# Reordering the prologue of a gated cross-attention and mixture-of-experts kernel: GpSimd's queue, the loads, the routed weights and the fillers

**Profiler page.** One profiled execution on the slowest core, in us unless ns is written; L12 is line 12 of the kernel. 1 busy time (PEld: TensorE's weight loads), 2 busy tenths in 40 slices (PEclk: granted clock), 3 DMA queues, 4 the chain that ended last, 5 costly groups with the idle time before them and its releaser, 6 DMA issues.

```text
span 95.8 us, 1059 instructions; the slowest of 8 cores (92.9 to 95.8 us)
## 1 busy us (share of the span) xinstructions
PE 82.1 (86%) x323; PEld 58.4 (61%) x323; DVE 57.4 (60%) x135; ACT 42.6 (44%) x61; POOL 33.3 (35%) x51
## 2 busy tenths in 40 slices
PE   6997868950789999999999999999999777777990
PEld 2335647720467997988888885665587444444860
DVE  5206422003722518896990990767889999999651
ACT  3310032200639005746999988957799800000000
POOL 6002600086664400002999508595222222220000
PEclk9999555579555555599999999999999999999999
DMA  0889999999993000000298004164956555664003
GB/s 15 160 258 272 271 303 287 302 370 323 295 261 114 0 0 3 0 0 0 29 330 298 7 3 176 43 219 157 322 181 219 219 219 221 243 241 171 0 0 110
DMA packets 5477, 15.91 MB, mean 166 GB/s; under 512 B 864, under 2 KB 1376, under 8 KB 5472
## 3 DMA queue, kind: packets, MB, share of 16 engines
q0 software_dynamic: 2880, 10.09, 31.7%
q1 hardware_dynamic: 2304, 5.29, 18.4%
q10 hardware_dynamic: 288, 0.46, 1.8%
HBM read 9.29 MB, written 0.26 MB: 100 GB/s over the span
## 4 chain that ended last, share of the span: by engine, by line
PE 50%; DMA 16%; DVE 16%; issue 7%; POOL 5%; ACT 3%; SPq 0%; DVEq 0%; POOLq 0%; ACTq 0%
PE banks L848 10%; DMA up_hi<-in_up 10%; PE banks L854 9%; PE banks L849 9%; DVE g_lo L630 8%; DMA x_s<-in_x_tok 6%; PE banks L880 5%; PE banks L822 4%; DVE own L623 3%; PE banks L871 2%; PE banks L892 2%; PE banks L900 2%; POOL up_lo L325 1%; PE banks L811 1%; POOL up_hi L383 1%
## 5 line engine op out<-in xcount | busy, mean ns | idle before, releaser
L325 POOL TENSOR_TENSOR up_lo<-up_raw,up_hi 128x512 fp32r<-128x512 f32 (+1 forms) x7 | 9.9, 1434 | 21.9 <-DVE vw L709 11.8
L848 PE MATMUL banks<-x_hi,up_hi 128*128 128x512 f32 x34 | 16.4, 482 | 0.6 <-ACT x_hi L471 0.6
L623 DVE TENSOR_TENSOR own<-own,banks 128x1024 f32<-128x1024 f32 x11 | 13.1, 1214 | 5.0 <-ACT own L491 5.0
L487 ACT ACTIVATE own<-banks 128x1024 f32<-128x1024 f32 x13 | 13.1, 1037 | 6.2 <-PE banks L854 6.1
L849 PE MATMUL banks<-x_hi,up_lo 128*128 128x512 f32 x34 | 14.3, 422 | 0.0
L854 PE MATMUL banks<-x_lo,up_hi 128*128 128x512 f32 x34 | 14.3, 427 | 0.0
L491 ACT ACTIVATE own<-own 128x1024 f32<-128x1024 f32 x13 | 13.5, 1062 | 0.0
L892 PE MATMUL banks<-g_lo,dn_hi 128*128 128x512 f32 x24 | 8.3, 426 | 3.6 <-DVE g_lo L630 3.6
L630 DVE TENSOR_TENSOR g_lo<-own,g_hi 128x1024 fp32r<-128x1024 f32 x8 | 9.9, 1250 | 0.0
L888 PE MATMUL banks<-g_hi,dn_hi 128*128 128x512 f32 x24 | 9.9, 412 | 0.0
L889 PE MATMUL banks<-g_hi,dn_lo 128*128 128x512 f32 x24 | 9.5, 397 | 0.0
(11 more groups left out here) (152 smaller groups left out, 122.0 us busy)
## 6 DMA issues: line engine op xcount, KB each, us to landing
g_hi<-own POOLq DMA_DIRECT2D x8, 512.0 KB, 2.9
dn_raw<-in_dn SPq DMA_DIRECT2D x4, 512.0 KB, 14.4
g_hi<-up_raw POOLq DMA_DIRECT2D x4, 512.0 KB, 2.9
dn_hi<-in_dn POOLq DMA_DIRECT2D x3, 512.0 KB, 5.1
up_raw<-in_up SPq DMA_DIRECT2D x2, 512.0 KB, 7.9
up_hi<-in_up POOLq DMA_DIRECT2D x2, 512.0 KB, 6.8
up_raw<-in_up SPq DMA_DIRECT2D x1, 640.0 KB, 10.0
up_hi<-in_up POOLq DMA_DIRECT2D x1, 640.0 KB, 6.8
```

The lines of the kernel that those rows point to most:

```text
L325: eng.tensor_tensor(up_lo[:, UP_PIECES[p], :], up_raw[:, UP_PIECES[p], :], up_hi[:, UP_PIECES[p], :].bitcast(F32), ALU.subtract).then_inc( ...
L487: act.activation(act_t[j], h_ps[SLOT_OF[j]], ACT.Relu).then_inc(s_relu, 1)
L623: dve.tensor_tensor(act_t[j], act_t[j], weight.unsqueeze(1).to_broadcast([P, PAIR, NTOK]), ALU.mult).then_inc(s_g[j], PAIR)
L848: pe.matmul(h, up_hi[:, i, :], x_hi[:], start=True, stop=False)
```

**Timings so far.**

| | value |
|---|---|
| time, median of 3 runs | 97.15 us (96.3 to 97.24) |
| span of the profiled execution, slowest core (core 0) | 95.8 us |
| spans of the eight cores | 92.9 to 95.8 us |
| busy: TensorE / VectorE / ScalarE / GpSimd | 82.1 / 57.4 / 42.6 / 33.3 us |
| first expert up product starts | 28.85 us |
| routed weights transposed on TensorE | 52.26 us |
| last subtraction of an activation's low part | 87.86 us |

**Task.**

```python
x = x + tanh(g_xattn) * xattn(layernorm(x), ctx, ctx)
x = x + tanh(g_ffn)  * ffn(layernorm(x))

def xattn(query, key, value):            # one 8-wide head, tiled 16 times
    q = query @ Wq + bq; k = key @ Wk + bk; v = value @ Wv + bv
    s = q @ k.T / sqrt(128)
    s = (s - mean(s)) / (std(s, ddof=1) + 1e-8)      # the sigma of the change
    a = softmax(s + where(mask, -1e-32, 0))
    return tile(a @ v, 16) @ Wout + bout

def ffn(x):                              # 64 experts of width 64, 8 chosen; a shared part of 256
    score = sigmoid(x @ router_w.T)
    tidx = top8 of (score + bias) within the best 4 of 8 groups
    combine[t, tidx] = 2.5 * score[t, tidx] / sum
    routed = sum_e combine[:, e] * (relu(x @ up[e])**2 @ down[e])
    return routed + relu(x @ shared_up)**2 @ shared_down
```

**Patch.** GpSimd issues three high-part loads of the up weights ahead of sigma, and does the first low part and the loads of chunks 3 and 4 behind it. It no longer waits for the context before the first of these. x goes first on SyncE's load queue, and the small parameters and the context go first on ScalarE's. SyncE no longer waits for the context before the up weights, but waits for the up weights' fourth chunk before it issues the down weights. The routed weights are transposed behind pair 6, not 9. One later low part on GpSimd waits for the first weighted activation, not for the combine weights. Of the fillers only the first 8 stay; 7 are left out.

```diff
-ROUTED_WEIGHTS = 9
+ROUTED_WEIGHTS = 6
-WARM = [8, 6, 1, 0, 0]
+WARM = [8, 0, 0, 0, 0]
@@ sync
-            for dst, src, s in ((pa_s, pa, l_pa), (x_s, x_tok, l_x), (xT, xT_in, l_xT), (mask_u8, mask, l_mask)):
+            for dst, src, s in ((x_s, x_tok, l_x), (xT, xT_in, l_xT), (mask_u8, mask, l_mask)):
                 sp.dma_start(dst[:], src).then_inc(s, 16)
 
-            sp.wait_ge(l_ctx, 16)
             for c, units in enumerate(UP_CHUNKS):
                 sp.dma_start(up_raw[:, units, :], up[:, units, :]).then_inc(l_up[c], 16)
+            sp.wait_ge(l_up[3], 16)
             for c, units in enumerate(DN_CHUNKS):
@@ gpsimd
-            pool.wait_ge(l_ctx, 16)
-            up_high(0)
-            up_high(1)
-            up_low(pool, 0)
-            up_high(2)
-            up_high(3)
+            for c in range(3):
+                up_high(c)
 
             pool.wait_ge(s_var, 1)
             pool.tensor_tensor(sigma[:], var_s[:], pos_half[:], ALU.pow).then_inc(s_sigma, 1)
 
             pool.wait_ge(s_rz, 1)
+            up_high(3)
             up_high(4)
-            for p in range(1, UP_LO_EARLY):
+            for p in range(UP_LO_EARLY):
                 up_low(pool, p)
@@
-            pool.wait_ge(s_comb, NT)
+            pool.wait_ge(s_g[0], PAIR)
             up_low(pool, UP_LO_EARLY + 1)
@@ scalar
-            for dst, src, s in ((ctxT, ctxT_in, l_ctx), (pb_s, pb, l_pb)):
+            for dst, src, s in ((pa_s, pa, l_pa), (ctxT, ctxT_in, l_ctx), (pb_s, pb, l_pb)):
                 act.dma_start(dst[:], src).then_inc(s, 16)
```

**Forecast.** Before the experts, the prediction took a chain through GpSimd's program order, with sigma late, as the bound; the clock came second. It summed 97.15 - 3.9 (wait) - 4 (clock) to about 89.5 us, range 86.5 to 94.0.

**Outcome.** Run time went down by 7.0%.

The kernel now takes 90.16 us (median of 4 runs, 89.89 to 90.71), where the kernel before took 96.97 us beside it. The ratio is 0.930, with a 95% interval of 0.923 to 0.936: 7% faster. The ratios here leave out runs in which the cores of one die were behind the others at a lower granted clock. In the profiled execution the slowest core is core 6, with 88.3 us, where it had been core 0 with 95.8 us.

The account below looks back on a forecast made before the run.

Parts of the forecast that it names:

- the case for which I had forecast 93 us: Most of the clock gain does not come, because sums of squares and logits, light work, let TensorE's clock fall.
- The wait of 3.9 us off the path: In the attention, with sigma starting near 14 us, TensorE finds the scores ready and no longer waits: 3.9 us less.
- The clock term of about 4 to 5 us: Without TensorE's idle stretch the clock may stay up into the up products: about 12 us shrink by about 5 us.
- Up to 1 us from x at the head of its queue: In the loads at the start, x on a queue of its own may give up to 1 us more.
- What the missing fillers take back: The 7 fillers left out on TensorE may take back the gain of up to 1 us from x.
- The routed weights bring little: Behind pair 6, VectorE weights pairs 1 to 4 sooner, but pair 5 still waits for ScalarE's square, 2.99 us.
- The way to a slower kernel: Shared DMA engines delay the router's logits by 6 us, TensorE stands at the routed weights, time 98 us; slower: chance 0.03.

**Why the prediction was right.**

The forecast was 89.5 us (its terms add up to 89.25) and the measurement 90.16 us, from 96.97 us before. The wait that was to go did go. But the number is closer than the account behind it: the clock fell in the up products, the case for which I had forecast 93 us, and gave its gain in other ways; and the missing fillers cost more than I had allowed. That these misses nearly cancelled is luck.

**The main cause is that TensorE no longer waits for sigma, and sigma's place in GpSimd's order is enough for that.** With that edit alone the kernel took 88.48 us against 97.4 us, ratio 0.909, which is more than the whole change gives (0.930). Before, sigma stood behind a low part that waited for its load until 19.58 us, and started at 21.90 us, 8 us behind the variance. TensorE stood idle for 3.86 us because of it. In the changed kernel sigma starts 0.24 us behind the variance on the same core and that wait is gone. It is not the only cure: with sigma still behind that low part and everything else as changed, the loads came sooner, sigma started at 17.97 us in the median core, and the kernel took 91.4 us, ratio 0.938, where I had expected 95 to 98 us. The forecast gave the whole of this gain to sigma's place and none to the earlier loads.

**The wait of 3.9 us off the path: right in size.** On core 0 the first up product moved from 28.85 to 22.18 us, 6.67 us. The wait is 3.86 us of that. The stretch from the first matmul that adds x in the attention's banks to the first up product took 5.51 us beside the wait before, and takes 3.33 us now, which gives 2.2 us. The last 0.6 us is the value product, 3.03 us and not 3.78 us. Over the eight cores the wait had been 3.5 to 5.9 us, 4.5 us in the middle, so core 0 was a low reading.

**The clock term of about 4 to 5 us: right in sum, wrong in place.** I put all of it into the up products, where the clock might stay up. It did not: the granted clock fell to 0.50 there again, around the sums of squares and the logits. On core 0 it was 0.62 in 24 to 28 us and 0.53 in 28 to 32 us, then 1.00; before, it had been 0.50 from 24 up to 40.5 us. The stretch from the first up to the first down product gave 1.8 us on core 0 (29.27 to 27.47 us) and 2.5 us in the middle of the cores. The attention ahead of it gave most of the 2.2 us above: its eight matmuls ran at 2.4 GHz, in 1.13 us and not 2.05 us. Why the lower level now ends so much sooner is not shown. The two rows from which I worked out the term do not give it either: 16 matmuls in 4.50 us and 52 in 11.50 us are of mixed shapes, 0.28 and 0.22 us each, and would take 2.6 us off 12 us; the up products' own matmuls followed each other every 0.43 us at 0.50 and every 0.23 us at 1.00.

Before, on core 0, the upper level came while TensorE waited for sigma, and was spent on the wait. That the idle stretch costs the clock shows in the old kernel with 28 constant matmuls ahead of the wait and sigma as late as ever: its median core went from 94.2 to 90.75 us, 2.4 us of it behind the start of sigma. But two cores lost the upper level again, and with 94.4 and 94.6 us they held the kernel at 96.24 us. The Trainium skill, in "TensorE: Matmul & The Clock Gate", section "What's actually happening", puts it as "the default state is throttled, and activity releases the throttle"; the trace agrees, with 0.50 behind the idle stretch and 1.00 in the same attention matmuls when they follow other work.

**Up to 1 us from x at the head of its queue: wrong.** x did come sooner, its statistics starting at 4.06 us on core 6, where they had started at 5.68 us. And x had been waited for: before, TensorE stood idle 0.69 us on core 0 for the keys, which VectorE took up only behind the statistics of x. But the same edit brought the context later, at 7.02 us in the median core and not 4.14, and the keys' matmuls then waited for that. With the 7 fillers in place the variance was at 12.55 us with the new loads and at 12.57 us with the old ones. With the old loads put back and all else as changed, the kernel took 89.48 us, ratio 0.920, so the new order gives nothing in the changed kernel.

**What the missing fillers take back: named, and too small.** I had set it against the gain from x, at up to 1 us. The gain from x did not come, and leaving out the 7 fillers put the first up product 1.2 us later with the new loads (23.08 against 21.85 us) and 1.7 us later with the old ones (23.29 against 21.57 us). Without them the keys' eight matmuls took 1.87 us in the median core, not 1.06 us, and the eight of x with the query weights 1.85 us, not 1.04 us. With the fillers back the kernel took 91.33 us on a chip on which the kernel before took 98.72 us, a ratio between 0.918 and 0.925, by which of its runs are taken, against 0.930. So in the prologue the whole difference between sigma's place alone and the full change, 21.57 and 23.08 us at the first up product, is the fillers'; that it also is the whole of 0.909 against 0.930 is likely and not shown.

**The routed weights bring little: right.** With them put back behind pair 9, on that chip, the ratio was 0.931 against 0.930. VectorE weighted pair 4 sooner, and then waited 4.35 us for ScalarE's square of pair 5, where it had waited 2.99 us. The last stretch, from the first down product to the end, kept its length: 37.7 and 37.8 us.

**The way to a slower kernel did not come.** The high parts of 512 KB took 10.6 us to land on core 6, where they had taken 7.6 us, and VectorE waited 0.4 to 1.9 us for one of them ahead of the logits. But the logits were not late: on core 0 VectorE read them 5.3 us behind the first up product, where it had been 6.5 us.

**What to carry to other kernels.**

An engine that runs in order is a queue: a tiny operation on the critical path (sigma, 1.03 us on 4 columns) must not stand behind one that waits for a load. If two parts of a change cure the same wait, either looks small as the last one added (0.938 without sigma's place, 0.930 with it), so try each part alone on the kernel before: here one edit of GpSimd's order beat the whole change (0.909). When a wait on TensorE goes away, price the matmuls behind it too, since the clock they run at depended here on whether there was an idle stretch ahead. For the same reason work that computes nothing is not free to remove: 7 fillers less put the first up product 1.2 to 1.7 us later.

**What the runs showed of the hardware.**

The clock that the profile records can be wrong, and the durations are the better witness. On core 6 of the changed kernel the windows give 1.00 from the start on, yet the value product took 3.78 us there and the keys' matmuls 1.87 us, as on cores at 0.50:

```profile
5.00:10.00 5.00, 2.10 (x10) 2.04 (x10) 0.78 (x8) 0.82 (x2) 2.80 (x4) 1.00 0.91 268
10.00:15.00 5.00, 4.26 (x38) 3.35 (x38) 1.35 (x8) 0.55 (x2) 0.00 (x0) 1.00 1.03 313
```

```profile
7.53 1.87 PE L749 MATMUL banks<-pa_s,ctxT 128*128 128x8 f32 x8 [2.62 <-DMA ctxT<-in_ctxT]
...
17.33 3.78 PE L801 MATMUL banks<-m,ctxT_v 128*128 128x256 f32 x8 [0.24 <-ACT m L443]
```

A fall to the lower level is missing from the record, and so the mean clocks of 0.98 of three cores say nothing good of them: core 6 is the slowest. The Trainium skill, in "TensorE: Matmul & The Clock Gate", section "Seeing it yourself", warns that the clock's trace events have been observed to be unreliable, and this trace agrees.

A multiplication on VectorE can be held up by GpSimd. In the kernel before, a low part, three DMA issues and two more low parts of GpSimd fell on the weighting of pair 0 (core 0):

```profile
L621 DVE TENSOR_TENSOR own<-own,ctxT x2: 1271/2432/3593, 45.5 to 46.7; 128x512 f32<-128x512 f32 x2
L621 DVE TENSOR_TENSOR own<-own,banks x2: 678/682/686, 52.7 to 53.3; 128x512 f32<-128x512 f32 x2
```

Minimum, median and maximum are in ns: one took 3593 ns, where the like of it took 680. The changed kernel makes GpSimd wait for that weighting, and both took at most 691 ns. The Trainium skill says in "GPSIMD Engine Reference", section "1. Specifications", that the two engines share their SBUF interfaces, with contention for VectorE instructions with two SBUF inputs; this row agrees (own and ctxT both lie in SBUF). Which of GpSimd's two kinds of work held it up was not tried, and it does not always go this way: on core 1 both multiplications took 680 ns, and GpSimd's low part took 2.28 us, not 1.30 us. It seems to have cost nothing at the end here, since VectorE waited 2.49 us behind it for the routed weights.

Last, on the other chip, on which the kernels with the fillers back and with the routed weights behind pair 9 ran, the granted clock stood at 0.81 in the middle of the up products, a value between the two levels:

```profile
44.00:48.00 4.00, 4.00 (x16) 3.32 (x16) 1.22 (x1) 3.32 (x4) 3.16 (x4) 0.81 0.22 70
48.00:52.00 4.00, 4.00 (x13) 2.46 (x12) 0.92 (x1) 3.38 (x4) 1.55 (x2) 0.81 0.24 87
```

This is core 0 with the fillers back. In the same windows of the changed kernel, on its own chip, it was 1.00 with 18 and 15 matmuls. This fits the 98.72 us of the kernel before there, of which there is no trace, and the two later stretches of the kernel with the fillers back: 27.3 us from the first up to the first down product and 38.7 us from there to the end in the median core, where the change has 25.8 and 37.7 us. Across the two chips I compare ratios, and moments of the prologue, which lie ahead of this stretch.
